# The input part of a GRU's r and z gates is put into PSUM by an f32 identity product, and ScalarE reads the gates from PSUM

### Which function is being tuned?

```python
x = x + attn(fhn(cond, cond, x))   # fhn: RK4 recurrence over T=256; attn: 16 heads, causal
x = x + moe(gru(cond, x))          # gru: recurrence over T=256; moe: 32 experts, top 4, and a shared one

# one RK4 step: four derivatives, each with tanh(q) @ coupling.T
# one GRU step:
gi = x @ W_ih + b_ih
gh = h @ W_hh + b_hh
r = sigmoid(i_r + h_r); z = sigmoid(i_z + h_z)
n = tanh(i_n + r * h_n)
h = (1 - z) * n + z * h
```

### What does the change do?

The identity product `open_gates` is issued by TensorE in stage 3, for the GRU step that follows; it carries the start flag of the `rz` bank, which the first hidden product carried before. The addition on VectorE is gone, and ScalarE's tanh reads `rz` itself. The semaphore `gate_pre` now counts once per step.

```diff
@@ allocate_pipeline
-    m.gpre, m.gate = sb("gpre", [P, 3, S8]), sb("gate", [P, 3, S8])
+    m.gpre, m.gate = sb("gpre", [P, S8]), sb("gate", [P, 3, S8])
@@ TensorE
+            def open_gates(v):
+
+                if v:
+                    pe.wait_ge(gate_act, 2 * v - 1)
+                if v % TW == 0:
+                    pe.wait_ge(gi_sb, 6 * (v // TW) + 4)
+                mm(rz[:, 0:2 * S8], m.ident[:], m.gi[v // TW % 2][:, v % TW, 0:2 * S8], start=True, stop=False, skip_group_check=True)
+
@@ TensorE, stage 0
-                    gates(side, ((0, 0), (S8, 1)), [m.Whh_lo, m.Whh_hi], m.h_hi, True, False)
+                    gates(side, ((0, 0), (S8, 1)), [m.Whh_lo, m.Whh_hi], m.h_hi, False, False)
@@ TensorE, after stage 1's products
+                if s == 3 and gru_step(u + 1) is not None:
+                    open_gates(gru_step(u + 1))
@@ ScalarE
                 if v is not None and s == 2:
-                    act.wait_ge(gate_pre, 2 * v + 1)
-                    f(m.gate[:, 0:2, :], m.gpre[:, 0:2, :], ACT.Tanh, scale=0.5).then_inc(gate_act, 1)
+                    act.wait_ge(rz_done, v + 1)
+                    if v:
+                        act.wait_ge(h_full, v)
+                    f(m.gate[:, 0:2, :].rearrange("p g n -> p (g n)"), rz[:, 0:2 * S8], ACT.Tanh, scale=0.5).then_inc(gate_act, 1)
                 if v is not None and s == 3:
-                    act.wait_ge(gate_pre, 2 * v + 2)
-                    f(m.gate[:, 2, :], m.gpre[:, 2, :], ACT.Tanh).then_inc(gate_act, 1)
+                    act.wait_ge(gate_pre, v + 1)
+                    f(m.gate[:, 2, :], m.gpre[:], ACT.Tanh).then_inc(gate_act, 1)
@@ VectorE, stage1
-                if gru:
-                    dve.wait_ge(rz_done, v + 1)
-                    if v % TW == 0:
-                        dve.wait_ge(gi_sb, 6 * (v // TW) + 4)
-                    tt(m.gpre[:, 0:2, :].rearrange("p g n -> p (g n)"), rz[:, 0:2 * S8], m.gi[v // TW % 2][:, v % TW, 0:2 * S8], ALU.add
-                       ).then_inc(gate_pre, 1)
@@ VectorE, stage3
-                    fma(m.gpre[:, 2, :], m.rn[:], 0.5, m.gi[v // TW % 2][:, v % TW, 2 * S8:3 * S8]).then_inc(gate_pre, 1)
+                    fma(m.gpre[:], m.rn[:], 0.5, m.gi[v // TW % 2][:, v % TW, 2 * S8:3 * S8]).then_inc(gate_pre, 1)
```

### What does the profiler show before the change?

How to read it: one execution, slowest core, us unless ns; L and a number is a source line. 1 busy time by engine, 2 the same in 40 slices (tenths; PEclk the granted TensorE clock), 3 DMA queues, 4 the chain that set the end, 5 groups by cost and what they waited for, 6 DMA issues and landing times. The chain is left out here.

```text
span 1596.1 us, 63596 instructions
## 1 busy us (share of the span) xinstructions
PE 1280.2 (80%) x22048; PEld 1030.0 (65%) x22048; DVE 1189.6 (75%) x10830; ACT 743.9 (47%) x4108; POOL 64.8 (4%) x77
## 2 busy tenths in 40 slices
PE   2335888899999999999999999999878646798860
PEld 1224666677787777778777777877767644355540
DVE  7999777799999999998998999898333443523323
ACT  2333444465665666656565665665444323112320
POOL 0000000000000000000000000000000000430016
PEclk9999999999999999999999999999999755899985
DMA  5000122222222222222222222222222002116854
GB/s 202 1 2 22 56 71 62 61 68 72 77 78 77 70 70 78 77 72 68 75 66 67 73 77 66 75 71 70 80 86 68 7 2 87 53 60 201 249 173 119
DMA packets 86361, 124.10 MB, mean 78 GB/s; under 512 B 16608, under 2 KB 59424, under 8 KB 85408
## 3 DMA queue, kind: packets, MB, share of 16 engines
q1 hardware_dynamic: 82976, 111.74, 23.4%
q0 software_dynamic: 3072, 8.39, 1.7%
HBM read 98.05 MB, written 13.63 MB: 70 GB/s over the span
## 5 line engine op out<-in xcount | busy, mean ns | idle before, releaser
L462 ACT ACTIVATE T<-U 128x8 f16<-128x8 f32 x1024 | 214.3, 209 | 416.3 <-DVE U L495 401.2
L255 PE MATMUL bank<-T,C_hi 128*128 128x4 f16 x4096 | 263.5, 169 | 163.0 <-ACT T L462 148.2
L255 PEld LDWEIGHTS bank<-T,C_hi 128*128 128x128 f16 x4096 | 192.8, 101 | 271.0 <-ACT T L462 232.6
L267 PE MATMUL bank<-h_hi,Whh_lo 128*128 128x64 f16 (+1 forms) x3072 | 254.2, 190 | 45.9 <-DVE h_hi L495 45.7
L267 PE MATMUL bank<-h_hi,Whh_hi 128*128 128x64 f16 (+1 forms) x3072 | 254.2, 190 | 0.0
L267 PEld LDWEIGHTS bank<-h_hi,Whh_lo 128*128 128x128 bf16 x3072 | 203.9, 98 | 53.1 <-DVE h_hi L495 52.6
L267 PEld LDWEIGHTS bank<-h_hi,Whh_hi 128*128 128x128 f16 x3072 | 206.9, 99 | 0.4
L463 ACT ACTIVATE T<-U 128x8 f32<-128x8 f32 x1024 | 197.3, 193 | 0.0
L267 PE MATMUL bank<-h_lo,Whh_hi 128*128 128x64 bf16 (+1 forms) x3072 | 174.4, 189 | 0.0
L495 DVE SCALAR_TENSOR_TENSOR U<-bank,U 128x8 f32<-128x8 f32 x768 | 124.7, 162 | 23.4 <-PE bank L255 14.2
L507 DVE SCALAR_TENSOR_TENSOR pair<-t,U 128x16 f32<-128x16 f32 x768 | 134.2, 175 | 0.1
(11 more groups left out here) (192 smaller groups left out, 3054.2 us busy)
## 6 DMA issues: line engine op xcount, KB each, us to landing
wbuf<-in_wqkv SPq DMA_DIRECT2D x128, 384.0 KB, 3.5
wo<-in_wo SPq DMA_DIRECT2D x128, 128.0 KB, 2.2
wgu<-in_wgu SPq DMA_DIRECT2D x32, 352.0 KB, 4.5
V<-vrow SPq DMA_DIRECT2D x512, 16.0 KB, 2.4
wdn<-in_wdn SPq DMA_DIRECT2D x32, 176.0 KB
x_exchange<-V SPq DMA_DIRECT2D x4, 1024.0 KB, 13.8
xe<-x_exchange SPq DMA_DIRECT2D x32, 128.0 KB, 2.6
y_exchange<-y SPq DMA_DIRECT2D x32, 128.0 KB, 4.5
```

The costliest lines, as they stand in the source:

```text
L255: last = mm(bank[:, B * mo:B * mo + B], w[:, k, P * mo:P * mo + P], x[:, B * k:B * k + B], start=(start and mo == 0 and k == 0), stop=(sto ...
L267: last = mm(copies[:, :, at + B * mo:at + B * mo + B], w[:, k, D * g + P * mo:D * g + P * mo + P], x[:, B * k:B * k + B].unsqueeze(1).broa ...
L462: f(m.T16[u % 2][:, SLOT[s], :], m.U[:, s, 0, :], ACT.Tanh).then_inc(t16_ready, 1)
```

### How fast was the old version?

| | |
|---|---|
| time, median of 3 (lowest to highest) | 1594.84 us (1594.01 to 1599.19) |
| profiled execution | 1598.21 us, span 1596.1 us |
| TensorE matmul busy | 1280.2 us (80%) |
| TensorE weight load busy | 1030.0 us (65%) |
| VectorE busy | 1189.6 us (75%) |
| ScalarE busy | 743.9 us (47%) |
| addition of `gi` to `rz` (L639), 256 times | 43.1 us, 168 ns each; 89.4 us idle before it |

### What did the forecast say?

RK4's recurrence was taken to bound 185 GRU steps, the GRU's own loop the last 71, 36 of them together with attention. 7 + 4 + 2 - 3 = 10 us saved gave 1585 us, range 1573 to 1598.

### Faster or slower?

The edit saved 0.66% of the run time.

| | before | after |
|---|---|---|
| time, median of 10 | 1598.61 us | 1588.11 us |
| lowest to highest | 1594.01 to 1601.16 | 1580.16 to 1590.98 |
| ratio of after to before, 95% interval | | 0.9934 [0.9922, 0.9947] |
| profiled execution's span | 1596.1 us | 1584.0 us |

A forecast was written before the change was run, and what follows sets the result against it.

The forecast's parts named there:

- GRU alone, forecast 4 us: Last 35 steps, after attention: ScalarE may start 0.21 us earlier, candidate's products leave 0.12 of it; 35 x 0.12 = 4 us.
- a gain of 7 us forecast: Every second step beside RK4: row maximum and the argument behind it start 0.08 us earlier; 92 x 0.08 = 7 us.
- a price of 3: Beside RK4, TensorE: the added f32 product goes ahead of the next stage's coupling products; 3 us lost.
- the weight load of the product: TensorE, one added f32 product per step: its weight load is the cost, 0.13 us by four such loads in 0.52.
- most of it would be absorbed: Beside RK4: most of the 0.13 us load hides, as the next stage has most VectorE work; 3 us lost.
- perhaps 2 us: The 36 tail steps shared with attention: the GRU's loop without the addition saves perhaps 2 us.
- The strongest way to a slower kernel: TensorE already behind beside RK4: 0.13 us paid in all 185 steps (24 us), gain swallowed, about 1612 us; slower 0.13.

### Why was the prediction right in its sum and wrong in two of its terms?

The change made the kernel 10.5 us faster (1598.61 to 1588.11 us, ratio 0.9934 [0.9922, 0.9947]); 1585 us, 10 us faster, had been forecast. The sum was right in part by luck. By the two profiled executions most of the time was saved in the last 71 of the 256 GRU steps: 5.0 us in the GRU alone and 5.3 us in the steps shared with attention, against 1.3 us beside RK4. About 5 us of that are the change's own, by the traces: 3.5 us from a shorter step of the GRU alone and 1.3 us beside RK4. The rest is where TensorE's instruction packets fell among DMA stores (3.5 us) and where the granted clock fell for 3.4 us at a time (some 3 us). With the change in the last 71 steps alone the kernel took 1584.6 us against 1598.31; with it in the first 185 alone, 1598.35.

**GRU alone, forecast 4 us: right, at 3.5.** The addition took 0.21 us of the loop, and 0.12 of it was forecast to be had, because the multiply of the gate with the candidate's part also needs the candidate's products. The step fell from 2.42 to 2.30 us. With four of the candidate's products left out as well it fell to 2.19 us, so those products are what holds it. The stretch became 5.0 us shorter, more than the 4 forecast, but 1.5 of it is the clock: 16 recorded products of the GRU's input part took 3.57 us before, at a granted clock of 1.2 GHz, and 2.05 after, at 2.4 GHz. With 192 instructions added early and the addition kept they took 2.05 us too, and the stretch was 1.5 us shorter. What is left is 0.12 us in most steps, less about 0.24 us in each of two steps of 2.54 us.

**Beside RK4, a gain of 7 us forecast and a price of 3: both are there, and the net is 1.3 us where 4 was forecast.** The addition on VectorE gives time only where attention's row maximum stands behind it. There the time from the half-step base to the next argument fell by the 0.08 us forecast, and the whole stage by 0.057 us in the mean of 92, 5.2 us in all. The stage after the identity product grew by 0.045 us in the mean of 92, 4.1 us. How the net is parted depends on the order. With the product left out of the changed kernel the stretch was 2.9 us shorter (783.0 to 780.1), so the missing addition gave 4.2. With the product added to the kernel before and the addition kept, it was 5.0 us longer (784.3 to 789.3, the kernel 1.0023 [1.0006, 1.004] of its time), so the missing addition gave 6.3.

**The step that was misread is the weight load of the product.** It was taken as 0.13 us, a quarter of a row with four f32 loads in 0.52 us. But those four loads belong to two products of the program, so one f32 product is two loads, 0.26 us by the same row; the trace of after has 0.30 us for the two. That most of it would be absorbed was right: it is paid in every second step, and there by 0.045 us in the mean.

**Steps shared with attention, forecast "perhaps 2 us" from the shorter GRU loop: 5.3 us, and the wrong cause.** In every head these steps wait for four DMA stores of V, whose landing starts attention's next product 0.09 us later; the gates are not in that loop. From the landing to the next head's first store it took 2.71 us with the addition and without it. The stores land 3.6 us after issue when no packet of TensorE's instruction stream comes among them, and 5.0 us when one starts 2.1 to 2.9 us after the first store. The added products change where the 256-instruction packets fall, and the mean landing went from 4.75 to 4.54 us, 3.5 us over 17 heads. Another 1.5 us lay in three loops of before that overlap two stretches at the lower clock. So nothing that the missing addition gave is to be seen there. That the place of the packets alone can move the time is shown by a run that leaves the gates as they are: with 32 unread products and their loads added early in the changed kernel, the shared stretch fell from 128.9 to 120.4 us and the ratio to the kernel before from 0.9934 to 0.9887 [0.9859, 0.9916]. The same test on the kernel before was weaker: with 192 instructions ahead, in 9 of 17 heads no packet stood among the stores (in the kernel before in 5), and the profiled stretch fell by 6.0 us, but the time stayed within its interval (0.9989 [0.9973, 1.0006]).

The strongest way to a slower kernel, TensorE paying for the product in all 185 steps and 24 us in all, did not come about: in the steps between, the stage after the product did not grow (1.280 to 1.269 us). The sum came out because a net gain beside RK4 that was too large by 3 us stood against one in the shared steps that was too small by 3 us, and because the clock added 1.5 us to the GRU alone.

These parts are read from one profiled execution of each kernel. They add to the 12.1 us by which those two differ, with 0.5 us from the stretches that do nothing of the change, and not to the medians' 10.5.

### What carries over to other kernels?

Price an operation taken off a loop by what else the next operation waits for: here 0.12 of 0.21 us, since the candidate's products were nearly as late. An operation that an engine does while it would wait anyway costs nothing until a second one stands behind it. Before it is moved to another engine, look whether that engine pays more (here an f32 product was two weight loads). Where a loop closes on small DMA stores, compare their landings head by head between two kernels before the difference is put down to an edit: any edit of the instruction count can move the instruction packets. Compare the granted clock of the two traces too, stretch by stretch.

### What did the runs show of the hardware that was not expected?

- With a 16 KB instruction packet among them, four 16 KB stores landed after 5.0 us in the mean, without one after 3.6. When it fell at the first store instead (11 heads of after), from the first issue to the fourth took 2.4 to 3.0 us in place of 1.8, and the stores landed after 4.5 us.
- One f32 product of 16 columns was recorded as two, with two weight loads that took 0.30 us together at a granted clock of 2.4 GHz and 0.50 us at 1.2.
- ScalarE's tanh of 128 x 16 took 172 ns in the mean from PSUM, 204 ns from SBUF in before.
- Two of the last 34 steps of the changed kernel took 2.54 us, the multiply starting 0.27 us after the modelled end of the products. They stand at the same two steps in the run with fewer candidate products. An 8 KB packet of another instruction queue (q14) started 0.7 us after each late multiply. Their cause is open.
- From 1256.9 us in before and 1253.4 in after, soon after attention's end, the granted clock was at 1.2 GHz for some 100 us.
